# Next batch's projections inside the attention's last head group, lagging output products, unread products on TensorE

**Trace summary.** The page is one execution under the profiler, slowest core; times in us unless marked ns, Lnnn a source line. Parts: engine busy times, 40 slices in busy tenths (PEclk is TensorE's granted clock), DMA queues, the critical chain, the costliest instruction groups (busy, mean ns, idle before and its releaser), DMA issues.

```text
span 1693.9 us, 25772 instructions
## 1 busy us (share of the span) xinstructions
PE 1423.8 (84%) x7580; PEld 991.2 (59%) x7581; DVE 774.4 (46%) x1640; ACT 625.2 (37%) x1327; POOL 329.9 (19%) x424
## 2 busy tenths in 40 slices
PE   4799998768999876899987799997619999999980
PEld 3555555545555654555555555554408888888870
DVE  3554443755454375544437655433563333333325
ACT  2124455212455421244552135453233333333323
POOL 5001111303111130311113031110051222222224
PEclk9768899866899986688998669899659999999995
DMA  4932210283221039222102922215051111111119
GB/s 141 228 60 39 39 40 2 100 172 92 38 39 41 1 112 173 78 38 39 41 1 111 169 83 39 38 40 199 21 166 43 51 50 53 50 50 50 50 40 298
DMA packets 87650, 131.78 MB, mean 78 GB/s; under 512 B 14881, under 2 KB 46753, under 8 KB 87393
## 3 DMA queue, kind: packets, MB, share of 16 engines
q1 hardware_dynamic: 73872, 100.91, 25.9%
q0 software_dynamic: 7936, 24.20, 3.9%
q10 hardware_dynamic: 5744, 5.43, 1.0%
HBM read 70.34 MB, written 40.98 MB: 66 GB/s over the span
## 4 chain that ended last, share of the span: by engine, by line
PE 67%; DVE 11%; DMA 6%; issue 5%; SPq 5%; POOL 3%; ACT 2%; DVEq 0%; ACTq 0%; POOLq 0%
PE ps L966 12%; PE ps L675 11%; PE ps L676 9%; PE ps L690 8%; PE ps L652 8%; PE ps L953 7%; PE ps L630 4%; DMA kas<-scr_k 3%; SPq L514 2%; PE ps L656 2%; PE ps L974 2%; DVE nmax L1154 2%; SPq L498 1%; POOL xs L464 1%; PE ps L936 1%
## 5 line engine op out<-in xcount | busy, mean ns | idle before, releaser
L1024 ACT ACTIVATE pT<-ps 128x512 f32<-128x512 f32 (+3 forms) x768 | 345.1, 493 | 499.3 <-PE ps L676 499.3
L652 PE MATMUL ps<-kas,qs 96*128 96x512 f32 (+2 forms) x768 | 270.7, 450 | 64.3 <-DMA kas<-scr_k 47.2
L675 PE MATMUL ps<-qs,kas 97*128 97x512 f32 (+2 forms) x768 | 320.6, 426 | 1.6 <-ACT pT L1024 0.5
L1154 DVE TENSOR_REDUCE nmax<-ps 128x1 f32<-128x640 f32 (+3 forms) x256 | 255.7, 1022 | 103.2 <-PE ps L656 99.6
L676 PE MATMUL ps<-qs,kbs 96*128 96x512 f32 (+2 forms) x768 | 278.7, 371 | 0.0
L675 PEld LDWEIGHTS ps<-qs,kas 97*128 97x128 f32 x768 | 156.6, 204 | 144.4 <-ACT pT L1024 116.0
L652 PEld LDWEIGHTS ps<-kas,qs 96*128 96x128 f32 x768 | 172.3, 250 | 92.8 <-DMA kas<-scr_k 41.6
L428 POOL TENSOR_SCALAR_AFFINE_SELECT pT<-pT 128x512 f32<-128x512 f32 x128 | 82.4, 643 | 667.1 <-ACT pT L1024 667.1
L1151 DVE TENSOR_REDUCE nmax<-ps 128x2 f32<-128x256 f32 (+3 forms) x128 | 105.2, 826 | 227.0 <-PE ps L656 223.9
L690 PE MATMUL ps<-pT,vaug 128*17 128x512 f32 (+3 forms) x1536 | 169.2, 513 | 11.0 <-POOL pT L428 10.9
L676 PEld LDWEIGHTS ps<-qs,kbs 96*128 96x128 f32 x768 | 156.7, 204 | 6.0
(11 more groups left out here) (194 smaller groups left out, 1733.1 us busy)
## 6 DMA issues: line engine op xcount, KB each, us to landing
xb<-xs SPq DMA_DIRECT2D x72, 129.0 KB, 2.1
scr_q<-stg SPq DMA_DIRECT2D x16, 512.0 KB, 3.1
scr_k<-stg SPq DMA_DIRECT2D x16, 512.0 KB, 2.8
qs<-rs SPq DMA_DIRECT2D x32, 256.0 KB, 8.2
kas<-rs SPq DMA_DIRECT2D x32, 256.0 KB, 8.3
qs<-scr_q SPq DMA_DIRECT2D x64, 128.0 KB, 5.6
kas<-scr_k SPq DMA_DIRECT2D x64, 128.0 KB, 6.5
kbs<-scr_k SPq DMA_DIRECT2D x64, 128.0 KB, 4.2
```

What stands on the lines that cost most here:

```text
L652: ins = pe.matmul(ps[:, slot + bank, 0:n_k], qs[0:KROWS, g % 2, h, i * P:(i + 1) * P], kas[0:KROWS, g % 2, h, k0:k0 + n_k], start=True, st ...
L675: pe.matmul(o, kas[:, g % 2, h, j * P:(j + 1) * P], qs[:, g % 2, h, w0:q1], start=True, stop=False)
L1024: act.activation(pT[:, u % 3, h, 0:q1 - q0], ps[:, s2_bank(n), q0 - w0:q1 - w0], ACT.Exp, scale=ATT_SCALE).then_inc(s_exp, 1)
L1154: dve.tensor_reduce(nmax[:, k:k + 1], ps[:, slot:slot + 2, :].rearrange("p s n -> p (s n)")[:, 0:(i + 1) * P], AX.X, ALU.max, negate=True) ...
```

**Old kernel.**

| | us |
| --- | --- |
| three runs | 1706.83, 1673.45, 1701.45 |
| median | 1701.45 |
| the profiled execution | 1695.71 |
| its span in the trace | 1693.9 |
| TensorE busy in the span | 1423.8 (84%) |
| VectorE busy | 774.4 (46%) |
| ScalarE busy | 625.2 (37%) |
| GpSimd busy | 329.9 (19%) |

**Computes.**

```
c_kv = x @ W_kv_down                      # latent, 128 wide
k, v = c_kv @ W_k_up, c_kv @ W_v_up       # 16 heads of 16
q, q_rope = x @ W_q, rotary(x @ W_q_rope) # rope part 32 wide, one for all heads
k_rope = rotary(c_kv @ W_k_rope)
s = (q.k + q_rope.k_rope) / sqrt(48), causal
x = layernorm(x + softmax(s) v @ W_o)
x = layernorm(x + cross_attention(x, ctx of 77 rows, mask))
x = layernorm(x + mixture of 8 experts, the best two of each row)
```

**Patch.**

*Projections.* The units of x, qr, ckv, kr, q and k (18 of 22, qr now ahead of ckv) move from the tail into group 3 of the attention of the batch before. Tables say after which step's scores they stand on PE (`LAST_PE`), after which step's exponentials their copies stand on ACT (`LAST_ACT`), and after which select the rope additions on POOL (`ROPE_STEPS`). DVE does all their low parts and ropes in a row behind the maxima of group 3. V0 and V1 stand behind turns 8 and 9, V2 and V3 in the middle of the transposes for the cross scores.

*Turns.* The W_O product and the residual add of turn t − 2 stand in pass t; the buffers of high and low part are three.

*First maxima.* The 25 units of the next batch's group 0 are spread: 0 to 3 ahead of the cross scores, 4 and 5 behind, 6 behind the transposes of the probabilities, 7 behind the context products, 8 and 9 ahead of the logits, 10 to 17 ahead of the counts, 18 to 24 behind. They use two slots of PSUM.

*Unread products.* `keep_warm` issues bf16 matmuls of 384 columns on constants, whose results nothing reads: 6 in the middle of the transposes for the cross scores (not in the last batch), 14 ahead of the transposes of the probabilities, 2 behind each of the 8 context products.

*Memory and queues.* The staging buffers are two and lie in the place of x (`xa`), probability buffers are two instead of three, `x1` and the residual live in `x2`, and other buffers change place. SP's `first_groups` places qs rope parts for group 0, saves parts 0 to 5, places kas, saves 6 and 7, waits for all, and loads group 0; then come the loads for group 1 in steps as the tail frees their place. The weights of six experts and w2 are loaded once the last batch's attention is done, those of the last two after its logits.

```diff
+LAST_PE = ((0, 1), (2, 3), (4,), (5,), (6,), (7,), (8, 9), (10,), (11, 12), (13, 14), (15, 16), (17,))
+LAST_ACT = ((0, 1), (2, 3), (), (4,), (6,), (7, 5), (), (10,), (11, 12), (13, 14, 8), (15, 16, 9), (17,))
...
-BEFORE_COUNTS = 8
+MIXED = 10
+BEFORE_COUNTS = MIXED + 8
...
-        stg = at("stg", [P, 4, 2, HALF], F32R, r1)
+        stg = at("stg", [P, 2, 2, HALF], F32R, xa_at)
-        pT = at("pT", [P, 3, HG, HALF], F32, r1)
+        pT = at("pT", [P, 2, HG, HALF], F32, r1)
...
+                def first_groups(b, first):
+                    sp.wait_ge(s_rs, b * 4 + 2)
+                    place_rope(qs[:, 0], 0, s_qk[0])
+                    for m in range(6):
+                        save_part(b, m)
+                    sp.wait_ge(s_rs, b * 4 + 4)
+                    sp.wait_ge(s_pr, b * N_PROJ + QK[3] + 1)
+                    place_rope(kas[:, 0], 2, s_qk[0])
+                    place_ones(0)
+                    for m in range(6, 8):
+                        save_part(b, m)
+                    for s in s_stg:
+                        sp.wait_ge(s, b * 64 + 64)
+                    for h in range(2):
+                        load_q(b, 0, h)
+                        load_k(b, 0, h)
...
+                            if then and g == NG - 1:
+                                for m in LAST_PE[u]:
+                                    proj(b + 1, m)
                             if u >= LAG:
                                 pv_step(b, g, u - LAG)
...
-                    for t in range(NT + 1):
+                    for t in range(NT + 2):
...
-                        nxt(t)
-                        if t >= 1:
+                        if then and t >= NT:
+                            proj(b + 1, VALUES[t - NT])
+                        if t >= 2:
+                            u = t - 2
                             pe.wait_ge(s_t2l, b * NT + u + 1)
...
+                    def keep_warm(bank, times):
+                        for _ in range(times):
+                            pe.matmul(ps[:, bank, 0:3 * P], idb, cst_b[:, :, :].rearrange("p c n -> p (c n)"), start=True, stop=True)
...
+                    turn(x2, s_ln1, s_t4, s_t4r, VALUES[2:])
+                    fill(0, 1, 2, 3)
...
-                    nxt(13, 14)
+                    fill(4, 5)
+                    keep_warm(0, 14)
                     pe.wait_ge(s_xe, b + 1)
...
-                        m = SPLIT[u] - 6
-                        if m >= 4:
-                            act.wait_ge(s_stg[m % 4], b * 32 + 16)
-                        high(stg[:, m % 4, 0, :])
+                        m = QK.index(u)
+                        if m >= 2:
+                            act.wait_ge(s_stg[m % 2], b * 64 + m // 2 * 16)
+                        high(stg[:, m % 2, 0, :])
```

More of the change, by code:

```diff
@@ L273, in layer @@
         s_rr, s_rs, s_vc = sem("rope_psum_read"), sem("rope_done"), sem("v_copied")
-        s_stg = [sem(f"stage{i}_saved") for i in range(4)]
+        s_stg = [sem(f"stage{i}_saved") for i in range(2)]
         s_qk = [[sem(f"heads_set{p}_half{h}") for h in range(2)] for p in range(2)]
@@ L544, in batch @@
-                    sp.dma_start(kas[KROWS:KROWS + 1, 1, :, :].bitcast(F32), one[0:HG * T // P, :]).then_inc(s_ones, 16)
+                        load_k(b, 1, h)
+                def batch(b, then):
                     for g in range(NG):
@@ L754, in first_maxima, with attention @@
                     s1_unit(b, 0, n)
-                def attention(b):
+                def attention(b, then):
                     def klow_here(g, h):
@@ L797, in batch, with fill @@
                 def batch(b, then):
-                    attention(b)
-                    def nxt(*units):
+                    attention(b, then)
+                    def fill(*units):
                         if then:
-                            for u in units:
-                                proj(b + 1, u)
+                            for n in units:
+                                first_maxima(b + 1, n)
                     pe.wait_ge(s_oT, b * NG + NG)
-                    for t in range(NT + 1):
+                    for t in range(NT + 2):
                         if t < NT:
+                            if then and t < 2:
+                                pe.wait_ge(s_pl, (b + 1) * N_SPLIT + N_SPLIT - 1 + t)
                             if t >= 2:
@@ L841, in turn @@
                             ins.then_inc(done_sem, 1)
-                            if t % 4 == 3:
-                                nxt(*units[t // 4])
-                    turn(x1, s_ln1, s_t4, s_t4r, ((9, 10, 11), (12,)))
+                            if then and t == 3:
+                                for m in between_:
+                                    proj(b + 1, m)
+                                if between_:
+                                    keep_warm(2, 6)
+                    turn(x2, s_ln1, s_t4, s_t4r, VALUES[2:])
+                    fill(0, 1, 2, 3)
                     for hf in range(2):
@@ L1009, in batch @@
                 def batch(b, then):
-                    def nxt(*units):
-                        if then:
-                            for u in units:
-                                proj(b + 1, u)
                     for g in range(NG):
@@ L1044, in copies @@
                                            ACT.Copy).then_inc(done_sem, 1)
-                            if t % 4 == 3:
-                                nxt(*units[t // 4])
-                    copies(s_t4, x1T, s_t4r, ((10, 11), (12,)))
-                    nxt(8, 9, 13, 14)
+                            if then and t == 3:
+                                for m in between_:
+                                    proj(b + 1, m)
+                    copies(s_t4, x1T, s_t4r, VALUES[2:])
                     act.wait_ge(s_sh, b + 1)
@@ L1163, in batch, with maxima_to @@
                     step = Steps(dve, s_dve, b, DVE_STEPS)
-                    def nxt(*units):
-                        if then:
-                            for u in units:
-                                proj(b + 1, u)
+                    m = 0
+                    def maxima_to(end):
+                        nonlocal m
+                        while then and m < end:
+                            maxima(b + 1, 0, m)
+                            m += 1
                     for g in range(1, NG):
@@ L1172, in batch @@
                             maxima(b, g, n)
+                    if then:
+                        for u in range(VALUES[0]):
+                            proj(b + 1, u)
                     dve.wait_ge(s_xr, b * 16 + 16)
@@ L1284, in batch @@
                     step(dve.reciprocal(sl[:, 2, :], sl[:, 1, :]))
-                    nxt(21)
-                    m = 0
-                    def maxima_to(end):
-                        nonlocal m
-                        while then and m < end:
-                            maxima(b + 1, 0, m)
-                            m += 1
                     halves = [slice(0, NT // 2), slice(NT // 2, NT)]
```

288 lines of the change are left out of this document (153 added, 135 removed).

**Predicted.** TensorE was taken to bound the last head group, and a chain through TensorE, ScalarE, VectorE and GpSimd the tail. 3 × (18.5 − 27.7) − 12 + 3 = −36.6 us against 1695.7 gave 1659 us, range 1643 to 1675.

**Effect.** New time over old: 0.9855, so faster.

The change takes the kernel from 1692.56 us to 1665.18 us, medians of 18 runs each. The ratio is 0.9855 with an interval of 0.9831 to 0.9878. It leaves out slow runs, four of the 18 of before and up to two of a kernel in the experiments (one of 4962 us), so that it differs from the 0.984 of the medians. The ratio is a gain of 1.45%, clear of the noise and under the two per cent. The runs of before spread from 1673 to 1707 us, those of after from 1652 to 1677.

What follows compares the result with a forecast made beforehand.

Steps and rivals of the forecast that it cites:

- Group 3: Last head group of batches 0 to 2: projections moved in cost 17 − 1 + 2.5 = +18.5 us per batch.
- the 49 to 52 us that I named as a sign: Group 3 of the first three batches should take this long, with TensorE busy above nine tenths.
- the 17 of the sum: TensorE's added work in group 3: transposes 1.7 us and 66 products 15.2 us, 17 us per batch.
- the 2.5 us for staging and ropes: Group 3: copies waiting for saves, and GpSimd's rope steps; 2.5 us per batch taken, from 0 up to 28.
- rival (c): Group 3: saves behind rope placements hold copies, exponentials and score products; 28 us per batch, 1736 us in all; chance 0.10.
- Turns: Output products lag two turns: a turn goes from 2.96 to 1.90 us, saving 8.4 us in the last batch.
- Tails: Group 3's end to next first score product, batches 0 to 2: 90.3 us against 118, −27.7 us per batch.
- 11 + 8: Tail stages in us: cross scores 11 (7.3 before), masks and softmax 8 (10.1 before).
- The loads of group 0's heads: Routing and maxima: TensorE's 10.9 us wait for these loads goes, with 8 us to spare.
- Unread matmuls: Tails: covered by TensorE's waits; if they hold the clock, the last batch gains 3.6 us from its cross attention on.
- Prologue: Fewer staging buffers, query rope ahead of latent, two maxima slots: 0 to +8 us, +3 taken.
- Rival (a): Start of next attention: clock carries over and 13.30 us at 0.50 halve, three times; −20, 1639 us; chance 0.15.

**Why the prediction was right.**

**Direction and size.** The time, 1665.18, lies 6 us above the forecast of 1659 and inside its own range. The sum of the traces, 35.7, is close to the forecast's 36.6, but two of its terms were off by more than 9 us each, in opposite ways, so the closeness is luck. The medians moved by 27.4 us, three quarters of the forecast; the two executions that were traced lie further apart than that.

**Group 3: right.** 17.5 us per batch against 18.5, from the true start of the group; the 49 to 52 us that I named as a sign began at the earlier border of the earlier trace rows. TensorE is busy 17.1 us more, as the 17 of the sum had it, and its idle time went from 2.0 to 2.3 us, so the 2.5 us for staging and ropes were hardly needed. Copies did wait for saves there, 2.62 us at most. In the last group of batch 1 exponentials stood behind such a copy, though their first scores were ready some 0.8 us before:

```profile
570.59 0.60 ACT L1048 ACTIVATE stg<-ps 128x512 fp32r<-128x512 f32 x1 [2.62 <-DMA scr_q<-stg]
571.08 1.63 ACT L1078 ACTIVATE pT<-ps 128x384 f32<-128x384 f32 x4
```

So the first steps of rival (c) did come about, but TensorE had work of its own between, and that group took 48.1 us against 47.7 in the other two.

**Turns: right in mechanism, a little low.** VectorE's residual adds in two turns of the last batch of after, which answer to the earlier trace rows:

```profile
1145.13 0.41 DVE L1287 TENSOR_TENSOR x<-ps,x 128x256 f32<-128x256 f32 x1
...
1146.94 0.41 DVE L1287 TENSOR_TENSOR x<-ps,x 128x256 f32<-128x256 f32 x1
```

The turn is 1.81 us, and the wait is gone. I had 1.90, and the turns gained 10.0 us in the last batch against 8.4. What I did not see is the size of what I was counting. I priced the lag as one of three gains; the runs show that the move of the projections needs it. Without the lag the same kernel is 1.6% slower than before, with it 1.45% faster; the lag alone in the kernel before gives 1.15% by its ratio and some 0.7% by its trace.

**Tails: right, low by 3.6 us each.** The cross scores, masks and softmax took 13.3 us where I had 11 + 8. I let V2, V3 and six unread matmuls count in full; in batch 0 they ran from 315.1 to 317.8 us, beside the first norm, which VectorE ended at 318.8. The loads of group 0's heads are hidden as forecast: the first maxima of the next batch no longer wait for one.

**Unread matmuls: right that the cover holds, wrong on their worth.** They cost nothing in their place: behind the fourteen TensorE still waits 1.34 us for the softmax. They held the clock at 1.00 up to the second norm, but not in the logits, which took 8.8, 7.1 and 10.0 us in the three batches where I had 6.3. In the last batch the stretch behind the turns gained 2.0 us (12.0 − 10.0), not 3.6, since the score products ahead of them still took 4.62 us.

The Trainium skill (TensorE: Matmul & The Clock Gate, section "A second HAM failure mode: psum-queue depth-cycling") says that short idles between groups of matmuls make the clock swing. The trace agrees in the turns without the lag (0.60 in batch 0) and in the second norm without the unread matmuls (0.75), and does not in the last batch's turns with the lag: 0.99, though TensorE is busy in 15.98 of 20.50 us there.

**What I missed: group 0, 12.5 us.** The step that failed is the one that ended the tail at the first score product and left out what that product would meet. GpSimd's sixteen scatters, 1.27 us apart, are released by routing, and group 0's first select is queued behind them. The tail shortened ahead of them by more than they moved, so the first product with v waited for 1.3 to 5.2 us, 8.1 in all. In batch 2 the clock also stayed lower behind the wait, 0.86 for the rest of the group against 0.97 before, which is another 4.3 us. I had left the scatter out of the cost of the change since it wasn't touched. With the row slots earlier this wait goes, and group 0 comes back to 47 to 49 us, though the tails then take 5 to 11 us more in all.

**Prologue: +6.2, not +3.** The copies to staging in the prologue of after, on ScalarE:

```profile
46.67 0.60 ACT L1048 ACTIVATE stg<-ps 128x512 fp32r<-128x512 f32 x1 [3.13 <-DMA scr_q<-stg]
...
52.67 0.60 ACT L1048 ACTIVATE stg<-ps 128x512 fp32r<-128x512 f32 x1 [4.15 <-DMA scr_q<-stg]
...
56.78 0.60 ACT L1048 ACTIVATE stg<-ps 128x512 fp32r<-128x512 f32 x1 [2.28 <-DMA scr_k<-stg]
```

Three waits for a save, 3.13, 4.15 and 2.28 us; with three short ones they come to 11.6 us, where the kernel before has four of 5.9 in all. That is 5.7 of the 6.2. I had taken one or two of 2.05 from the earlier trace rows; with two buffers every second part waits long. No run changed the number of buffers alone.

**Rival (a)** didn't come about in the changed kernel: the start of group 0 stayed at 0.50 in all three batches. The experiments show that it was to be had in two batches of three, with twenty matmuls at the loop's end and some beside the maxima, and that it pays only once the scatters are out of the way.

**What to carry to other kernels.**

When independent work is moved out of a dependent loop on the bound engine, the loop's own round trip comes to light, and with it a low clock: lag the loop's product in the same change. When a chain is shortened, look at who is queued on the engines beside it (here GpSimd's scatters) at the new place where it ends; an engine off the path can decide what the gain is worth. Unread matmuls in TensorE's waits cost nothing here where they end before the wait does, and by the traces they pay where what follows at full clock is TensorE's own work; in the second norm, where VectorE is busy nearly throughout, they don't.

**What was not expected of the hardware.**

At the end of a loop TensorE stood idle for 4.00 us with no releaser in the profile; twenty matmuls issued just ahead ran in that time, and 1.21 us of it was left. The same turn took 3.86 us with a wait of 1.74 at the lower clock and 2.96 with a wait of 1.07 at the upper one; turns with that wait ran at 0.60 in one batch and at 0.82 to 0.88 in another, and turns of 1.81 us without it at 0.99. Sixteen scatters stood 1.27 us apart on GpSimd's queue, and TensorE waited up to 5.23 us for the select behind them.
